# A graph network on one core: the finished tiles' VectorE work is spread over the chunk, and output rows are stored first

## The chip, the cores and the metric

The kernel runs on one core of a Trainium2 chip. The metric is the device time of one execution in microseconds; three runs of the kernel before gave 6319.76, 6322.94 and 6326.38, median 6322.94. A core has five engines that run their own instruction streams and meet at semaphores: TensorE (PE, with its weight loads PEld), VectorE (DVE), ScalarE (ACT), GpSimd (POOL) and SyncE (SP, which here only issues DMAs).

## The reference

Input are 12500 nodes with 256 features, and 200000 edges sorted by destination. Three edge passes follow one another, cut to what matters:

```
h  = relu(layernorm(x))                                  # pre-norm
x1 = x + h @ W_self.T + b + mean(h[src] by dst) @ W_neigh.T      # pass 1, SAGE
h1 = relu(layernorm(x1))
for layer in (0, 1):                                     # passes 2 and 3, GAT, 4 heads of 64
    z  = h1 @ W;  el = sum(z*al);  er = sum(z*ar)        # per head
    e  = leaky_relu(el[src] + er[dst])
    a  = exp(e - max over dst) / sum over dst            # segment softmax
    h1 = elu(sum over dst of a * z[src]  +  h1  +  b)
out = x1 + h1
```

## The kernel before

Each pass is one call of `aggregate`: "sage", "gat0" (flag `mid`) and "gat1" (flag `final`); `gat` is true in the last two. I call them the first, second and third loop. The edges are cut into 98 chunks of 2048, in order of destination. A chunk has 16 columns of 128 edges, in four quads. GpSimd gathers the source rows of a chunk by 16 indirect DMAs (`gather`, L1156) into one of three slots. ScalarE makes one-hot matrices of destinations, TensorE multiplies them with the gathered rows (`quad`, L1329), and VectorE adds the products of a quad into an accumulator in SBUF (`add`, L1513).

In the two GAT loops the rows have first to be weighted. That is the attention chain, made for chunk n+1 while chunk n is added up. Its links, with the engine:

1. `pack_el` (VectorE, L1551) copies the scores out of the gathered rows; `el_rows` (TensorE, L1384) transposes them.
2. `local_maxima` (VectorE, L1541, L1543, L1563, L1566): two scans and the ends of each column; `tile_ends` (TensorE, L1390).
3. `carries` (VectorE, L1574 to L1579) and `carry_rows` (TensorE, L1397, in the middle of quad 2).
4. `exponents` (VectorE, L1586 to L1611), then `weigh` (ScalarE, L1226), `w_cols` (TensorE, L1406) and `scale` (VectorE, L1620).

After `weigh`, ScalarE goes on with `elu_exp` (L1007, L1009), the `er` values of a later chunk (L1216), a one-hot quad and the copies of transposed one-hots (L1201). TensorE's `er_products` (L1377) of chunk n+2 need these, and stand in its order ahead of the next chunk's first quad. So `weigh` of one chunk leads through ScalarE and TensorE to `el_rows` of the next. In the second loop TensorE also has the next layer's work between them: transposes of the finished rows (L941) behind quad 0, and their products (L956) behind quad 1, ahead of `el_rows`.

Nodes whose last edge lies in an earlier chunk are finished: two tiles of 128 nodes per chunk. VectorE divides their sums (`attend`: L980, L983, L987), adds the old features (L997; in the third loop first the bias, L992), and in the second loop clears the accumulator (L1000). ScalarE takes the exponential, `elu_out` (L1014) ends the ELU in the next chunk, and in the third loop L1020 adds `x1`. SyncE loads the old features (`hin_load`, L918), stores the finished rows (`out_store`, L927), and loads `x1` (L922) or stores the next layer's rows (L935). VectorE's order in a chunk of the GAT loops is written out by hand in `chunk`; every engine works strictly in its own order.

Of the kernel before, what the change touches and what calls it, by code (L numbers as in the profile page):

```python
# [31 lines left out]
P = 128  # L32
# [9 lines left out]
NCH = -(-EDGES // CE)  # L42
# [9 lines left out]
AW = HEADS * (HD + 1)  # L52
# [11 lines left out]
PAIRS = 2  # L64
# [26 lines left out]
def gnn_kernel(nc, x, src, dst, w_neigh, w_self, b_self,  # L91
               w0, al0, ar0, b0, w1, al1, ar1, b1, out):
    ctx = ExitStack()
    with ctx:
# [143 lines left out]
        def acc_cols(tile, lo, n):  # L238
            return accf[:, bass.ds(tile * AW + lo, n)]
# [457 lines left out]
        def aggregate(name, table, gat, mid=False, final=False):  # L697
# [4 lines left out]
            s = {}  # L702
# [270 lines left out]
            def attend(dve, n, tiles, tail=False):  # L973
                V = nc.vector
                if not tail:
                    dve.wait_ge(s["rescaled"], n + 1)
                    dve.sem_inc(dve_turn, 1)
                for m in range(PAIRS):
                    sums = accf[:, bass.ds(tiles[m] * AW, AW)].rearrange("p (h d) -> p h d", h=HEADS)[:, :, HD]
                    V.tensor_scalar(node_inv[:, m * HEADS:(m + 1) * HEADS], sums, 1e-30, None,  # L980
                                    ALU.max).then_inc(s["fin_den"], 1)
                dve.wait_ge(s["fin_den"], PAIRS * n + PAIRS)
                V.reciprocal(node_inv[:, :], node_inv[:, :]).then_inc(s["fin_inv"], 1)  # L983
                dve.wait_ge(s["fin_inv"], n + 1)
                for m in range(PAIRS):
                    v = accf[:, bass.ds(tiles[m] * AW, AW)].rearrange("p (h d) -> p h d", h=HEADS)
                    V.tensor_tensor(node_a[:, m, :].rearrange("p (h d) -> p h d", h=HEADS), v[:, :, 0:HD],  # L987
                                    node_inv[:, m * HEADS:(m + 1) * HEADS].unsqueeze(2)
                                    .broadcast_to([P, HEADS, HD]), ALU.mult).then_inc(s["fin_div"], 1)
                dve.wait_ge(s["fin_hin"], 16 * PAIRS * n + 16 * PAIRS)  # L990
# [6 lines left out]
                V.tensor_tensor(node_a, node_a, node_in[:, :, :], ALU.add).then_inc(s["fin_a"], 1)  # L997
                if mid:
                    for m in range(PAIRS):
                        V.tensor_copy(acc_cols(tiles[m], 0, AW),  # L1000
                                      zero_c[:, 0:1].broadcast_to([P, AW])).then_inc(s["fin_zero"], 1)

            def elu_exp(act, n, first=False):
                act.wait_ge(s["fin_a"], n + 1)
# [6 lines left out]
            def elu_out(dve, n):  # L1011
                V = nc.vector
                dve.wait_ge(s["fin_exp"], n + 1)
                V.scalar_tensor_tensor(out=node_e[:, :, :], in0=node_e[:, :, :], scalar=-1.0, in1=node_a,  # L1014
                                       op0=ALU.add, op1=ALU.max).then_inc(s["fin_out" if mid else "fin_elu"], 1)
                if mid:
                    return
                dve.wait_ge(s["fin_elu"], n + 1)
                dve.wait_ge(s["fin_xin"], 16 * PAIRS * n + 16 * PAIRS)
                V.tensor_tensor(node_e[:, :, :], node_e[:, :, :], node_x, ALU.add).then_inc(s["fin_out"], 1)  # L1020

            with nc.Fori(0, rounds) as rnd:  # L1022
                with nc.Block() as block:

                    @block.sync
                    def _(sp):
# [52 lines left out]

                        def final_moves(n, first=False, second=False, last=False):  # L1080
                            tiles = slot_tiles(sp, PAIRS * n, (1 if last else 2) * PAIRS)
                            if not last:
                                sp.wait_ge(s["fin_a"], n + 1)
                                sp.sem_inc(sp_turn, 1)
                                if not first and not second:
                                    sp.wait_ge(s["fin_stored"], 16 * PAIRS * (n - 1))
                                    sp.sem_inc(sp_turn, 1)
                                hin_load(sp, tiles[PAIRS:])
                            if not first:
                                out_store(sp, n - 1, stored_tiles(n - 1))  # L1090
# [398 lines left out]
                    def _(dve):  # L1489
# [150 lines left out]
                        def chunk(g, c, ga=None, left=2, first=False):  # L1640
# [13 lines left out]
                            if gat:  # L1654
                                if not start:
                                    elu_out(dve, g.n + (c - 1))
                                attend(dve, n, slot_tiles(dve, PAIRS * n, PAIRS))
                            if more:
                                pack_el(g1, c1, left - 1)
                            add(g, c, 0, base[0], first)  # L1660
                            if more:
                                local_maxima(g1, c1)
                            if ahead:
# [3 lines left out]
                            add(g, c, 1, base[1], first)  # L1667
                            if more:
                                exponents(c1, n + 1)
                            if not gat:  # L1670
# [37 lines left out]
                            chunk(at(dve, ITER), c, left=TAIL - 1 - c)  # L1708
                        if gat:
                            elu_out(dve, NCH - 1)  # L1710
                        if not gat:
                            z_tails(dve, NCH - 1, slot_tiles(dve, PAIRS * (NCH - 1), PAIRS))

# [41 lines left out]
            if final:  # L1755
                with nc.Block() as block:
# [20 lines left out]
                    @block.vector  # L1777
                    def _(dve):
                        for i in range(2):
                            attend(dve, i, [DONE - 1 + i + m for m in range(PAIRS)], tail=True)  # L1780
                            elu_out(dve, i)

                return

# [100 lines left out]
```

## Time and profile before

| | |
|---|---|
| median of 3 runs | 6322.94 us |
| profiled execution, its own time | 6324.62 us |
| span, first to last instruction | 6322.7 us |
| gathers of the first loop | 158 to 2130 us |
| gathers of the second loop | 2198 to 4184 us |
| gathers of the third loop | 4258 to 6259 us |
| busy share PE / POOL / DVE / ACT | 78% / 72% / 67% / 61% |
| granted TensorE clock, 2320 to 4100 us | 1.00 |
| granted TensorE clock, 4380 to 6200 us | 0.92 |

A row of the timeline gives the start, the duration, the engine and line, the operation with what it writes and reads, and how many were merged; in brackets stands the idle time before it and what ended it. A matmul of 32-bit data shows as two records. "issue" is idle time for which the profile shows no release. In the second loop TensorE is busy 1552 of 1780 us, in the third VectorE 1506 of 1820.

### The profile page before, as it was taken

The page shows a single profiled execution, that of the slowest core. Times are in us where ns is not written, and L with a number is a line of the kernel's source. Part 1 is how long each engine was busy: PE and PEld are TensorE (multiplying, and loading weights), DVE is VectorE, ACT ScalarE, POOL GpSimd, SP SyncE. Part 2 cuts the span into 40 slices and gives each one's busy share as a digit, 9 for nine tenths or more (in the row PEclk, how much of TensorE's full clock was granted, in tenths as well). Part 3 has the DMA queues.
Part 4 walks back from the last instruction along what each step waited for, and adds up shares of the span by engine and source line. Part 5 has one row for each costly group of instructions (what it writes and reads, how often), then busy time and mean ns, then how long its engine had stood idle before and what let it go on. Part 6 is the DMA issues. An engine that isn't in the chain of part 4 may idle for free. (4 is left out here: it accounts for less than half of the span.)

```text
span 6322.7 us, 118952 instructions
## 1 busy us (share of the span) xinstructions
PE 4939.9 (78%) x24993; PEld 3842.2 (61%) x24993; DVE 4257.8 (67%) x12483; ACT 3876.2 (61%) x10738; POOL 4534.3 (72%) x4715
## 2 busy tenths in 40 slices
PE   1677777777777688888888888867888888888886
PEld 0566656666656466666666666655666666666664
DVE  6344444444444378888888877857888888888887
ACT  4555555555555367777777777746666666666664
POOL 0777777777777477777777777747777777777774
PEclk9888888888888799999999999988999999999998
DMA  7566666666666355555555555535555555555553
GB/s 220 167 176 177 178 177 175 177 177 178 177 177 176 117 138 149 150 149 150 149 149 147 150 150 148 146 98 138 148 148 145 147 148 148 144 149 148 146 147 110
DMA packets 656656, 978.53 MB, mean 155 GB/s; under 512 B 174315, under 2 KB 505706, under 8 KB 655756
## 3 DMA queue, kind: packets, MB, share of 16 engines
q0 software_dynamic: 225072, 627.70, 38.0%
q1 hardware_dynamic: 431270, 347.99, 17.6%
q14 instruction: 282, 2.31, 0.1%
q8 instruction: 32, 0.52, 0.0%
HBM read 786.14 MB, written 189.07 MB: 154 GB/s over the span
## 5 line engine op out<-in xcount | busy, mean ns | idle before, releaser
L1156 POOL DMA_INDIRECT slots<-z_tab,rec x3126 | 3034.7, 971 | 960.9 <-issue 950.6
L1329 PE MATMUL pair<-slots,onehot 128*128 128x260 f32 (+1 forms) x9408 | 2681.5, 428 | 606.7 <-DMA slots<-h_tab,rec 560.3
L1329 PEld LDWEIGHTS pair<-slots,onehot 128*128 128x128 f32 x9408 | 1855.2, 209 | 1004.8 <-issue 735.2
L1189 ACT ACTIVATE onehot<-lanes,rec 128x128 f32<-128x128 f32 x4704 | 1496.2, 390 | 1364.0 <-PE pair L1329 1351.6
L1156 POOL DMA_INDIRECT slots<-h_tab,rec x1563 | 1495.8, 957 | 479.6 <-issue 472.3
L1513 DVE SCALAR_TENSOR_TENSOR acc<-pair,rec,acc 128x260 f32 (+1 forms) x2352 | 1030.5, 478 | 677.3 <-PE pair L1329 639.1
L1620 DVE TENSOR_TENSOR slots<-slots,ps_w 128x1040 f32<-128x1040 f32 x784 | 941.5, 1222 | 104.2 <-PE ps_w L1406 91.7
L1377 PE MATMUL ps_x<-w_self_neigh,er_x 128*64 128x128 f32 x6272 | 847.5, 285 | 84.0 <-ACT w_self_neigh L1201 84.0
L1192 ACT ACTIVATE onehot<-onehot,one_c 128x512 f32<-128x512 f32 x1176 | 848.6, 722 | 38.2
L1377 PEld LDWEIGHTS ps_x<-w_self_neigh,er_x 128*64 128x64 f32 x6272 | 702.5, 142 | 204.2 <-ACT w_self_neigh L1201 157.2
L1362 PE MATMUL ps_d<-ident,onehot 128*128 128x128 f32 x1568 | 263.4, 295 | 158.5 <-ACT onehot L1192 158.2
L1362 PEld LDWEIGHTS ps_d<-ident,onehot 128*128 128x128 f32 x1568 | 198.5, 152 | 231.2 <-issue 211.0
L1216 ACT ACTIVATE er_low<-er_nodes,rec 128x4 f32 x1584 | 319.8, 284 | 17.2 <-DMA rec<-rec_tab 10.8
L1362 PE MATMUL pair<-ident,onehot 128*128 128x128 f32 x1568 | 253.8, 285 | 41.1 <-ACT onehot L1192 39.6
L1201 ACT ACTIVATE w_self_neigh<-ps_d 128x512 f32<-128x512 f32 x392 | 229.8, 586 | 71.9 <-PE ps_d L1362 68.6
L1201 ACT ACTIVATE w_self_neigh<-pair 128x512 f32<-128x512 f32 x392 | 233.8, 596 | 19.0 <-PE pair L1362 18.8
L1362 PEld LDWEIGHTS pair<-ident,onehot 128*128 128x128 f32 x1568 | 171.0, 143 | 73.6 <-issue 51.8
L1221 ACT ACTIVATE soft<-ps_x 64x128 f32<-64x128 f32 x196 | 53.3, 272 | 248.3 <-PE ps_x L1377 248.3
L1541 DVE TENSOR_TENSOR_SCAN soft<-soft,ps_c 64x128 f32<-64x128 f32 x196 | 79.3, 405 | 166.9 <-PE ps_c L1384 166.7
L845 PE MATMUL ps_d<-w_self_neigh,node_lhs 128*128 128x256 f32 x792 | 189.0, 382 | 0.7 <-ACT node_lhs L800 0.7
L1390 PE MATMUL ps_c<-ends,head_mask 64*4 64x32 f32 x392 | 44.1, 194 | 174.0 <-DVE ends L1566 173.2
L950 ACT ACTIVATE node_lhs<-ps_w 128x256 f32<-128x256 f32 x99 | 38.0, 384 | 218.0 <-PE ps_x L941 218.0
(224 smaller groups left out, 5558.8 us busy)
## 6 DMA issues: line engine op xcount, KB each, us to landing
z_tab<-node_z SPq DMA_DIRECT2D x396, 132.0 KB
node_in<-hin_tab SPq DMA_DIRECT2D x398, 128.0 KB
slots<-z_tab,rec POOLq DMA_INDIRECT x3126
node_lhs<-x_tab SPq DMA_DIRECT2D x200, 128.0 KB
out<-wz SPq DMA_DIRECT2D x199, 128.0 KB
node_in<-x_tab SPq DMA_DIRECT2D x198, 128.0 KB
x_tab<-node_in SPq DMA_DIRECT2D x198, 128.0 KB
hin_tab<-er_x SPq DMA_DIRECT2D x198, 128.0 KB
```

The source lines that it names most:

```text
L845: last = nc.tensor.matmul(ps_d[:, m * D:m * D + D], node_lhs[:, (2 * m + i) * P:(2 * m + i) * P + P], wnT[:, i, :], start=(i == 0), stop=( ...
L1156: pool.indirect_dma_start(slots[:, k, t, 0:width], None, table, bass.IndirectOffsetOnAxis(ap=rec[:, c, t:t + 1], axis=0),).then_inc(s["row ...
L1189: nc.scalar.activation(onehot[:, b, t, :], lanes[:, :], ACT.Abs, bias=rec_f[:, c, col:col + 1]).then_inc(s["wz0"], 1)
L1192: nc.scalar.activation(onehot[:, b, :, :], onehot[:, b, :, :], ACT.Relu, bias=one_c[:, 0:1], scale=-1.0).then_inc(s["onehot"], 1)
L1201: nc.scalar.activation(hotT[:, q % 2, :], turned[q % 2], ACT.Copy).then_inc(s["hot_c"], 1)
L1216: nc.scalar.activation(er_low[:, w, q, :], er_nodes[:, bass.ds((base[q] + w) * HEADS, HEADS)], ACT.Copy, scale=rec_f[:, c, col:col + 1]).t ...
L1329: last = T.matmul(banks[(QUADS * c + q) % BANKS][:, 0:cols_in], onehot[:, b, t, :], slots[:, k, q * QT + t, 0:cols_in], start=(t == 0), st ...
L1362: last = T.transpose(turned[q % 2][:, t * P:t * P + P], onehot[:, hot_buf(c, q), t, :], ident[:, :])
L1377: last = T.matmul(er_at, er_x[:, i * ROWS:(i + 1) * ROWS], hotT[:, q % 2, t * P:t * P + P], start=(i == 0), stop=(i == CT - 1))
L1513: V.scalar_tensor_tensor(out=to, in0=banks[(QUADS * c + q) % BANKS][:, 0:cols_in], scalar=rec_f[:, c, 2 * CT + 2 * q + w:2 * CT + 2 * q + ...
L1541: V.tensor_tensor_scan(out_f[:, :], pen[:, k, 0:P], el_at, left, ALU.add, ALU.max).then_inc(s[done_f], 1)
L1620: V.tensor_tensor(v, v, w.unsqueeze(3).broadcast_to([P, QT, HEADS, HD + 1]), ALU.mult).then_inc(s["scaled"], 1)
```

## The change

`attend` is cut into `divide`, `residual` and `clear`, and the `x1` addition leaves `elu_out` as `with_x1`. The first loop keeps its order. Of VectorE's instructions none is added or taken away; SyncE has some semaphore increments fewer.

```
             def final_moves(n, first=False, second=False, last=False):
                 tiles = slot_tiles(sp, PAIRS * n, (1 if last else 2) * PAIRS)
+                if not first:
+                    out_store(sp, n - 1, stored_tiles(n - 1))
                 if not last:
                     sp.wait_ge(s["fin_a"], n + 1)
                     sp.sem_inc(sp_turn, 1)
-                    if not first and not second:
-                        sp.wait_ge(s["fin_stored"], 16 * PAIRS * (n - 1))
+                    if mid and not first:
+                        sp.wait_ge(s["fin_stored"], 16 * PAIRS * n)
                         sp.sem_inc(sp_turn, 1)
                     hin_load(sp, tiles[PAIRS:])
-                if not first:
-                    out_store(sp, n - 1, stored_tiles(n - 1))
...
                 if gat:
                     if not start:
                         elu_out(dve, g.n + (c - 1))
-                    attend(dve, n, slot_tiles(dve, PAIRS * n, PAIRS))
+                    tiles = slot_tiles(dve, PAIRS * n, PAIRS)
+                    if mid:
+                        divide(dve, n, tiles)
+                        dve.wait_ge(s["fin_div"], PAIRS * n + PAIRS)
+                        dve.sem_inc(dve_turn, 1)
+                        clear(dve, tiles)
                 if more:
                     pack_el(g1, c1, left - 1)
                 add(g, c, 0, base[0], first)
+                if final and not start:
+                    with_x1(dve, g.n + (c - 1))
                 if more:
                     local_maxima(g1, c1)
+                if final:
+                    divide(dve, n, tiles)
                 if ahead:
                     er_windows(*step(g, c, 2), ga.n + c)
                 if more:
                     carries(slot(c1), n + 1)
                 add(g, c, 1, base[1], first)
+                if gat:
+                    residual(dve, n)
                 if more:
                     exponents(c1, n + 1)
```

VectorE in the second loop, before, from the end of `carries` (L1579) over the additions of quad 1 (L1513) to the first instructions of `exponents` (L1586); ISA and REGISTER_ALU rows set registers:

```order
L1579 SCALAR_TENSOR_TENSOR carry<-chain_pen,carry,ps_c 4x16
L1501 REGISTER_ALU
L1503 REGISTER_ALU
L1513 ISA
L1513 SCALAR_TENSOR_TENSOR acc<-pair,rec,acc 128x260
L1513 ISA
L1513 SCALAR_TENSOR_TENSOR acc<-pair,rec,acc 128x260
L1586 ISA scrap,edge_in<-ps_c,tile_mask 64x16
L1586 ISA edge_in 64x1
```

The same place in the changed kernel, where L1590 is the old L1579, L1524 the old L1513, L1597 the old L1586, and L1000 the old L997:

```order
L1590 SCALAR_TENSOR_TENSOR carry<-chain_pen,carry,ps_c 4x16
L1512 REGISTER_ALU
L1514 REGISTER_ALU
L1524 ISA
L1524 SCALAR_TENSOR_TENSOR acc<-pair,rec,acc 128x260
L1524 ISA
L1524 SCALAR_TENSOR_TENSOR acc<-pair,rec,acc 128x260
L993 ISA
L1000 TENSOR_TENSOR bias<-bias,node_in 128x512
L1597 ISA scrap,edge_in<-ps_c,tile_mask 64x16
L1597 ISA edge_in 64x1
```

The old features are now added between quad 1 and `exponents`; before, that stood ahead of the clearing, at the chunk's head.

VectorE in the third loop, before, between the column ends of `local_maxima` and `carries` (L1523 is `er_windows`, of a later chunk):

```order
L1563 TENSOR_SCALAR ends<-tile_mask,soft 64x16
L1566 TENSOR_SCALAR ends<-tile_mask,soft 64x16
L1520 ISA
L1522 REGISTER_ALU
L1523 TENSOR_TENSOR er_x<-er_low 128x16x4
L1574 COPY carry<-carry 4x1
```

There now (L1577 is the old L1566, L1534 the old L1523):

```order
L1577 TENSOR_SCALAR ends<-tile_mask,soft 64x16
L980 ISA
L980 TENSOR_SCALAR node_inv<-acc 128x4
L980 ISA
L980 TENSOR_SCALAR node_inv<-acc 128x4
L982 REGISTER_ALU
L983 RECIPROCAL node_inv<-node_inv 128x8
L987 ISA
L987 TENSOR_TENSOR bias<-acc,node_inv 128x256
L987 ISA
L987 TENSOR_TENSOR bias<-acc,node_inv 128x256
L1531 ISA
```

The division moved from the chunk's head to this place, between two links of the attention chain. Behind quad 1 the third loop has both its feature additions (bias, old features) ahead of `exponents`, and `x1` is added between quad 0 and `local_maxima`.

## Rows read from the trace of the kernel before

**Rows 1.** The page, part 1: engine, busy us, share of the span, xinstructions.
```profile
PE 4939.9 (78%) x24993; PEld 3842.2 (61%) x24993; DVE 4257.8 (67%) x12483; ACT 3876.2 (61%) x10738; POOL 4534.3 (72%) x4715
```

**Rows 2.** Instructions by line, GpSimd: second loop, then third (legend in the first line).
```profile
line engine op names shapes xcount | busy us, mean ns | idle before us <-releasers
L1156 POOL DMA_INDIRECT slots<-z_tab,rec x1563 | 1509.7, 966 | 479.9 <-issue 470.2 <-PE pair L1329 5.8 <-DMA rec<-rec_tab 4.0
...
L1156 POOL DMA_INDIRECT slots<-z_tab,rec x1563 | 1525.0, 976 | 481.0 <-issue 480.4 <-PE pair L1329 0.6
```

**Rows 3.** Timeline, VectorE: the score copy in chunks 2, 38 and 96, second loop.
```profile
2287.52 0.21 DVE L1551 COPY soft<-slots 128x64 f32<-128x64 f32 x1
...
3012.66 0.26 DVE L1551 COPY soft<-slots 128x64 f32<-128x64 f32 x1
...
4189.64 0.21 DVE L1551 COPY soft<-slots 128x64 f32<-128x64 f32 x1
```

**Rows 4.** Waits, 2320 to 4100 us: engine line waited for, us, times, longest.
```profile
DVE soft L1541 <- PE ps_c L1384: 130.4, 65, 2.7
```

**Rows 5.** Timeline, VectorE, one chunk of the second loop and the next one's head.
```profile
2613.06 0.41 DVE L1541 TENSOR_TENSOR_SCAN soft<-soft,ps_c 64x128 f32<-64x128 f32 x1 [1.59 <-PE ps_c L1384]
...
2614.89 0.88 DVE L1513 SCALAR_TENSOR_TENSOR acc<-pair,rec,acc 128x260 f32 x2
2615.90 0.17 DVE L1586 CUSTOM_DVE_ANT_0 scrap<-ps_c,tile_mask 64x16 f32<-64x16 f32 x1
...
2618.61 0.20 DVE L1611 TENSOR_SCALAR soft<-old,soft 64x1 f32<-64x1 f32 x1
...
2628.46 0.69 DVE L997 TENSOR_TENSOR bias<-bias,node_in 128x512 f32<-128x512 f32 x1
2629.07 0.50 DVE L1000 COPY acc<-zero_c 128x260 f32 x2
```

**Rows 6.** Timeline, TensorE and ScalarE, the same chunk.
```profile
2615.56 0.30 PE L1397 MATMUL ps_c<-carry,head_rows 4*64 4x32 f32 x2
...
2618.28 0.72 ACT L1192 ACTIVATE onehot<-onehot,one_c 128x512 f32<-128x512 f32 x1
2618.91 0.31 ACT L1226 ACTIVATE soft<-soft 64x129 f32<-64x129 f32 x1
...
2632.88 0.27 PE L1384 MATMUL ps_c<-ident,soft 128*64 128x128 f32 x1
```

**Rows 7.** Timeline, VectorE, chunk 2 of the third loop.
```profile
4341.38 0.31 DVE L980 TENSOR_SCALAR node_inv<-acc 128x4 f32 x2
...
4342.74 0.69 DVE L992 TENSOR_TENSOR node_in<-node_in,bias 128x512 f32<-128x512 f32 x1
...
4344.14 0.21 DVE L1551 COPY soft<-slots 128x64 f32<-128x64 f32 x1
...
4346.49 0.14 DVE L1574 COPY carry<-carry 4x1 f32<-4x1 f32 x1 [0.18 <-PE ps_c L1390]
...
4347.79 0.17 DVE L1586 CUSTOM_DVE_ANT_0 scrap<-ps_c,tile_mask 64x16 f32<-64x16 f32 x1
```

**Rows 8.** Timeline, TensorE and ScalarE, chunks 2 and 3 of the third loop.
```profile
4344.79 0.27 PE L1384 MATMUL ps_c<-ident,soft 128*64 128x128 f32 x1
...
4350.80 0.30 ACT L1226 ACTIVATE soft<-soft 64x129 f32<-64x129 f32 x1
...
4362.44 0.27 PE L1384 MATMUL ps_c<-ident,soft 128*64 128x128 f32 x1
```

**Rows 9.** Timeline, end of the third loop: last gather, then VectorE in its last two chunks.
```profile
6258.23 0.95 POOL L1156 DMA_INDIRECT slots<-z_tab,rec  x1 [0.30 <-issue]
...
6266.62 0.21 DVE L1551 COPY soft<-slots 128x64 f32<-128x64 f32 x1
...
6287.64 0.88 DVE L1513 SCALAR_TENSOR_TENSOR acc<-pair,rec,acc 128x260 f32 x2
...
6294.14 0.69 DVE L1020 TENSOR_TENSOR wz<-wz,node_lhs 128x512 f32<-128x512 f32 x1
```

More of the change, by code:

```diff
@@ L971, in z1_copies, with divide @@
                                          ps_m[m][:, D + HEADS:D + 2 * HEADS], ACT.Copy).then_inc(s["fin_zc"], 1)
-            def attend(dve, n, tiles, tail=False):
+            def divide(dve, n, tiles, tail=False):
                 V = nc.vector
@@ L989, in attend, with residual @@
                                     .broadcast_to([P, HEADS, HD]), ALU.mult).then_inc(s["fin_div"], 1)
+            def residual(dve, n):
+                V = nc.vector
                 dve.wait_ge(s["fin_hin"], 16 * PAIRS * n + 16 * PAIRS)
@@ L997, in attend, with clear @@
                 V.tensor_tensor(node_a, node_a, node_in[:, :, :], ALU.add).then_inc(s["fin_a"], 1)
+            def clear(dve, tiles):
+                V = nc.vector
+                for m in range(PAIRS):
+                    V.tensor_copy(acc_cols(tiles[m], 0, AW),
+                                  zero_c[:, 0:1].broadcast_to([P, AW])).then_inc(s["fin_zero"], 1)
+            def attend(dve, n, tiles, tail=False):
+                divide(dve, n, tiles, tail)
+                residual(dve, n)
                 if mid:
-                    for m in range(PAIRS):
-                        V.tensor_copy(acc_cols(tiles[m], 0, AW),
-                                      zero_c[:, 0:1].broadcast_to([P, AW])).then_inc(s["fin_zero"], 1)
+                    clear(dve, tiles)
             def elu_exp(act, n, first=False):
@@ L1015, in elu_out, with with_x1 @@
                                        op0=ALU.add, op1=ALU.max).then_inc(s["fin_out" if mid else "fin_elu"], 1)
-                if mid:
-                    return
+            def with_x1(dve, n):
+                V = nc.vector
                 dve.wait_ge(s["fin_elu"], n + 1)
@@ L1081, in final_moves @@
                             tiles = slot_tiles(sp, PAIRS * n, (1 if last else 2) * PAIRS)
+                            if not first:
+                                out_store(sp, n - 1, stored_tiles(n - 1))
                             if not last:
@@ L1084, in final_moves @@
                                 sp.sem_inc(sp_turn, 1)
-                                if not first and not second:
-                                    sp.wait_ge(s["fin_stored"], 16 * PAIRS * (n - 1))
+                                if mid and not first:
+                                    sp.wait_ge(s["fin_stored"], 16 * PAIRS * n)
                                     sp.sem_inc(sp_turn, 1)
                                 hin_load(sp, tiles[PAIRS:])
-                            if not first:
-                                out_store(sp, n - 1, stored_tiles(n - 1))
                             if final:
@@ L1656, in chunk @@
                                     elu_out(dve, g.n + (c - 1))
-                                attend(dve, n, slot_tiles(dve, PAIRS * n, PAIRS))
+                                tiles = slot_tiles(dve, PAIRS * n, PAIRS)
+                                if mid:
+                                    divide(dve, n, tiles)
+                                    dve.wait_ge(s["fin_div"], PAIRS * n + PAIRS)
+                                    dve.sem_inc(dve_turn, 1)
+                                    clear(dve, tiles)
                             if more:
@@ L1660, in chunk @@
                             add(g, c, 0, base[0], first)
+                            if final and not start:
+                                with_x1(dve, g.n + (c - 1))
                             if more:
                                 local_maxima(g1, c1)
+                            if final:
+                                divide(dve, n, tiles)
                             if ahead:
@@ L1667, in chunk @@
                             add(g, c, 1, base[1], first)
+                            if gat:
+                                residual(dve, n)
                             if more:
@@ L1710, in _ @@
                             elu_out(dve, NCH - 1)
+                        if final:
+                            with_x1(dve, NCH - 1)
                         if not gat:
@@ L1781, in _ @@
                             elu_out(dve, i)
+                            with_x1(dve, i)
                 return
```

## The prediction
> **What bounds the kernel now.** I read the busy shares first: no engine is near 100% [rows 1], so the bound is a pace or a chain. Then the gathers, one line of GpSimd per loop [rows 2]. In both GAT loops almost all its idle time is "issue", the same 0.3 us between one gather and the next; for TensorE, which frees its slots, it waited 5.8 and 0.6 us in all. So GpSimd runs at its own pace: (1509.7 + 479.9)/1563 = 1.273 us a gather in the second loop, 1.283 in the third, times 16 = 20.4 and 20.5 us a chunk. An undisturbed gather is the 0.95 with 0.30 ahead of it [rows 9], which makes 20.0.
>
> Is the rest far below that pace? The score copy marks a chunk on VectorE [rows 3]. Over the first 36 chunks shown it comes every (3012.66 - 2287.52)/36 = 20.14 us, over all 94 every (4189.64 - 2287.52)/94 = 20.23. The first number is below GpSimd's pace, so there the rest was behind and catching up, by its own limit; only later did it have to wait for rows. The second loop therefore has two bounds 0.2 to 0.3 us apart, and everything hangs on what sets 20.14.
>
> VectorE does not set it: it waits up to 2.7 us per chunk for the transposed scores, 130 us in 65 chunks [rows 4]. I follow the chain around once. L1541 starts when L1384 releases it, at 2613.06 [rows 5]. `exponents` starts at 2615.90: the quad-1 additions end at 2614.89 + 0.88 = 2615.77, and TensorE's L1397 ends at 2615.56 + 0.30 = 2615.86 [rows 6], so both end just before it. L1611 ends at 2618.81, `weigh` starts at 2618.91; the one-hot ahead of it on ScalarE lets it go at the same moment (2618.28 and some 0.63) [rows 5, 6]. From `weigh` ScalarE and TensorE work back to back to the next L1384 at 2632.88, 13.97 us. The turn is 6.2 us from L1384 to `weigh` plus 13.97: 20.1 to 20.2, the 20.14. The reader is to see that L997, L1000 and the division, at the chunk's head, stand ahead of VectorE's wait and cost nothing there.
>
> In the third loop TensorE lacks the next layer's work, and the chain turns faster: L1384 to L1384 takes 4362.44 - 4344.79 = 17.65 us [rows 8], of which 11.64 follow `weigh`. That loop is GpSimd's.
>
> **The change part by part.** *Second loop, feature addition moved.* One instruction per chunk leaves the cover of the wait for L1384 and stands now between quad 1 and `exponents`, a place with 0.13 us to spare on VectorE (2615.77 to 2615.90). It takes 0.69 us, and the next instruction started 0.61 us behind its start [rows 5]. So `exponents` is late by 0.61 - 0.1 = 0.5 to 0.69 us; I take 0.55, near the step seen. What is late next is `weigh`, and with it all that ScalarE and TensorE do back to back until the next L1384. The one-hot's tie hides nothing: it makes `weigh` no earlier, and no later. New turn: 20.14 + 0.55 = 20.69, over GpSimd's 20.4. Against the 20.23 had, 94 x 0.46 = 43 us. With 0.5 it is 94 x 0.41 = 39, with 0.69 94 x 0.60 = 56; if half of it hides somewhere, 94 x 0.18 = 17.
>
> *Second loop, clearing.* It now waits for the division directly. Behind it on VectorE stand the score copy and quad 0, and all three have the wait for L1384 in front of the next link (1.59 us in the chunk shown, [rows 5]): nothing. Were that cover gone, a pause of 0.2 us would cost 98 x 0.2 = 20 us.
>
> *Third loop.* The score copy and quad 0 come earlier, by `x1`, division and additions. That gains nothing while TensorE has its own quads 0 and 1 ahead of L1384. In exchange the division, 4342.74 - 4341.38 = 1.36 us, stands between `local_maxima` and `carries`, where 0.18 us were idle [rows 7]: 1.2 us more. Both additions, 4344.14 - 4342.74 = 1.40 us, stand ahead of `exponents`: 2.6 in all, with a pause or two for semaphores 2.7. The turn becomes 17.65 + 2.7 = 20.35. Its pace was (6266.62 - 4344.14)/94 = 20.45, from the score copies in chunks 2 and 96 [rows 7, 9]. So the chain comes up to GpSimd's pace and stays 0.1 us under it: no loss, with nothing in hand. Bounds: if only the additions count, 19.05, far below; if both come whole with 0.3 us of pauses, 17.65 + 3.06 = 20.7, and 94 x 0.25 = 24 us. The `x1` addition falls into VectorE's wait for L1384.
>
> *Ends.* After the last gather the last two chunks run without GpSimd: quad 0 of the last one starts at 6287.64, behind all of the finished tiles' work, and the last `x1` ends at 6294.83 [rows 9]. Now quad 0 comes first and the divisions fall between quads that wait for TensorE; I take 2 us off, between 0 and the 3.6 us that stood ahead of quad 0. The second loop's end has the same length as before.
>
> *SyncE.* Its DMAs are the same, two rows each. In the second and third loop the store goes ahead of the load of old features, whose release (the feature addition) is now half a chunk later; behind it wait the `z` store or the `x1` load. All are wanted in the next chunk, some 20 us off: nothing. If one were late, it would be a wait on VectorE ahead of the feature addition, which no row shows today.
>
> Sum, for the profiled execution: 43 + 0 - 2 = 41 us; span 6322.7 and 1.9 around it, 6324.6 + 41 = 6366. That execution is 1.7 us over the median, so 6364.
>
> The Trainium skill, "Perfetto Trace Analysis", section "Identifying the Most-Contended Engine", says to find the engine with the highest occupancy and improve that. By occupancy it is TensorE, 78% [rows 1], whose work the change leaves alone, and the sum would be 0. That is the first rival; the row on `exponents` speaks against it.
>
> **The rivals.** *No change.* The busiest engines keep their work, GpSimd's pace holds, and the late `exponents` is absorbed. For it: in chunks that wait for rows the chain has 20.4 - 20.14 = 0.26 us in hand, and two paths meet at `weigh`. Against: after `weigh` there is no slack, and 0.55 is twice what is in hand. Time 6323, with the ends' gain 6321.
>
> *Faster.* GpSimd is the bound, and its gathers are stretched by something that now falls elsewhere: the mean is 966 and 976 ns, not 950, so (16 + 26) ns x 1563 = 25 + 41 = 66 us is all there is to win [rows 2]. If the second loop's chain gave way and half of this went, 6323 - 33 - 2 = 6288. Against: the same VectorE instructions remain, and the second loop's chain must hold 20.0. The Trainium skill, "SBUF — State Buffer", section "Who interferes with whom", says that copies and tensor_scalar of VectorE in a 2-port mode block GpSimd, which then can't write descriptors. The longer gathers agree with it; no row here tells which VectorE instruction does it, and it gives no direction for moved ones.
>
> *Both chains bind.* The third loop's turn goes over GpSimd's pace too, because division, bias and addition come whole and each waits for a semaphore: 20.7 to 20.9 instead of 20.45, 94 x 0.25 to 0.45 = 24 to 42 us on top: 6364 + 33 = 6397. It decides as soon as the turn grows by more than 2.8 us. For it: three dependent links in a row. Against: idle 0.18 us and the quad-0 additions that now end early.
>
> **How the numbers follow.** A difference of 0.2%, 12.6 us, is about what a measurement of this kernel can tell from no change. Forecast (second loop slower, third as it was) 0.65; its own range 6335 to 6385, from 17 us with half hidden to 56 with the whole 0.69, and some us from the third loop. Both chains 0.12. No change 0.13. Faster 0.10. Slower by over 0.2% is 0.77, of the first two. The range goes from 6316, in the case of no change, which leaves out the faster case, to 6402, in the middle of the case of both.
>
> **What would show it.** In the second loop: score copies every 20.6 to 20.8 us, GpSimd waiting for TensorE's quads (now 5.8 us in all) by tens of us, and `exponents` starting directly behind the moved addition, with `weigh` 0.10 us behind its end and 13.97 us from there to L1384. In the third: `weigh` to L1384 still 11.6, L1384 to `weigh` near 8.7. I am wrong if the second loop keeps 20.2 us a chunk although the addition stands ahead of `exponents`, or if its L1384 comes earlier than 13.9 us after `weigh`.

## The result and the profile after

The changed kernel takes 6367.0 us (median of five executions, 6360.2 to 6410.3), 1.0081 times the kernel before (interval 1.0058 to 1.0103, five executions of each). The execution with the profile is the slowest of the five: 6410.3 us, 85.7 more than the profiled one of before (6324.6). The other four stand between 6360 and 6369. Most lines stand 11 lower in the changed kernel: L1395 is the score transposition that was L1384, L1237 the exponential (`weigh`, L1226), L1562 the score copy (L1551), L1552 the first scan (L1541), L1597 the start of `exponents` (L1586); the feature addition is L1000 (L997).

Where the 85.7 us are, from the score copies of chunks 2, 38 and 96 of the second loop and 2 and 96 of the third (timeline, VectorE: start, us, instruction), against [rows 3, 7, 9]:

```profile
2282.12 0.28 DVE L1562 COPY soft<-slots 128x64 f32<-128x64 f32 x1
...
3027.07 0.20 DVE L1562 COPY soft<-slots 128x64 f32<-128x64 f32 x1
...
4224.72 0.21 DVE L1562 COPY soft<-slots 128x64 f32<-128x64 f32 x1
...
4377.52 0.32 DVE L1562 COPY soft<-slots 128x64 f32<-128x64 f32 x1
...
6350.69 0.21 DVE L1562 COPY soft<-slots 128x64 f32<-128x64 f32 x1
```

The second loop's 94 chunks take 1942.6 us, 20.67 each, for 1902.1 and 20.23: +40.5. The third loop's take 1973.2, 20.99 each, for 1922.5 and 20.45: +50.7. Up to the second loop's first copy above it gains 5.4, of which 4.5 stand already at the end of the first loop's gathers (2125.1 us for 2129.6), in code that the change leaves alone; the passage to the third loop gains 1.7, the end (span 6408.4) loses 1.6. That is the 85.7.

The second loop first. GpSimd's gathers in both loops (lines, as in [rows 2]): it now waits for TensorE's quads, 35.0 and 41.0 us, where it waited 5.8 and 0.6. So in both loops something behind it sets the pace.

```profile
L1167 POOL DMA_INDIRECT slots<-z_tab,rec x1563 | 1504.8, 963 | 505.3 <-issue 466.4 <-PE pair L1340 35.0 <-DMA rec<-rec_tab 3.9
...
L1167 POOL DMA_INDIRECT slots<-z_tab,rec x1563 | 1523.7, 975 | 517.6 <-issue 476.6 <-PE pair L1340 41.0
```

One chunk of the second loop, in order of time (timeline, all engines, other rows left out; in brackets the idle time before and what ended it), against [rows 5, 6]:

```profile
3113.68 0.27 PE L1395 MATMUL ps_c<-ident,soft 128*64 128x128 f32 x1
3114.09 0.41 DVE L1552 TENSOR_TENSOR_SCAN soft<-soft,ps_c 64x128 f32<-64x128 f32 x1 [2.22 <-PE ps_c L1395]
...
3116.12 0.88 DVE L1524 SCALAR_TENSOR_TENSOR acc<-pair,rec,acc 128x260 f32 x2
3116.92 0.68 DVE L1000 TENSOR_TENSOR bias<-bias,node_in 128x512 f32<-128x512 f32 x1
3117.52 0.16 DVE L1597 CUSTOM_DVE_ANT_0 scrap<-ps_c,tile_mask 64x16 f32<-64x16 f32 x1
...
3119.51 0.72 ACT L1203 ACTIVATE onehot<-onehot,one_c 128x512 f32<-128x512 f32 x1
3120.22 0.20 DVE L1622 TENSOR_SCALAR soft<-old,soft 64x1 f32<-64x1 f32 x1
...
3120.51 0.31 ACT L1237 ACTIVATE soft<-soft 64x129 f32<-64x129 f32 x1 [0.28 <-DVE soft L1622]
...
3134.48 0.27 PE L1395 MATMUL ps_c<-ident,soft 128*64 128x128 f32 x1
```

The reader is to see L1000 between the quad-1 additions and L1597, the exponential waiting 0.28 us for VectorE's last row (before, the one-hot let it go at the same time), and 13.97 us from it to the next L1395, exactly as before. The part from L1395 to the exponential has a median of 6.64 us for 6.26. At the head VectorE waits longer for what it waited for before: `DVE soft L1552 <- PE ps_c L1395` is 247.4 us in 88 chunks, for [rows 4]'s 130.4 in 65.

The third loop repeats a pattern of six chunks (its body holds six): 21.1, 20.8, 22.2, 21.5, 20.4, 20.3 us. Here a long chunk, and one of 20.3 three chunks later (timeline, TensorE and ScalarE):

```profile
5227.89 0.31 ACT L1237 ACTIVATE soft<-soft 64x129 f32<-64x129 f32 x1 [1.90 <-DVE soft L1622]
5228.35 0.24 PE L1417 MATMUL ps_w<-ident,soft 64*128 64x64 f32 x1 [1.89 <-ACT soft L1237]
...
5234.54 3.45 PE L1388 MATMUL ps_x<-w_self_neigh,er_x 128*64 128x128 f32 x16
...
5241.54 0.27 PE L1395 MATMUL ps_c<-ident,soft 128*64 128x128 f32 x1
...
5292.08 0.31 ACT L1237 ACTIVATE soft<-soft 64x129 f32<-64x129 f32 x1 [1.83 <-DVE soft L1622]
...
5298.33 1.96 PE L1388 MATMUL ps_x<-w_self_neigh,er_x 128*64 128x128 f32 x16
...
5303.84 0.27 PE L1395 MATMUL ps_c<-ident,soft 128*64 128x128 f32 x1
...
5312.34 0.31 ACT L1237 ACTIVATE soft<-soft 64x129 f32<-64x129 f32 x1 [1.78 <-DVE soft L1622]
```

In the second the way from the exponential to L1395 is 11.76 us, and on to the next exponential 8.50: a turn of 20.26. In the first it is 13.65, and the same 16 products of L1388 take 3.45 us instead of 1.96. The granted clock, as a share of TensorE's full 2.4 GHz, in this place (windows: length, busy us of PE, PEld, DVE, ACT and POOL, granted clock, DMA share and GB/s):

```profile
5223.90:5230.80 6.90, 4.72 (x30) 3.35 (x28) 6.57 (x21) 4.88 (x16) 5.38 (x6) 1.00 0.66 186
5230.80:5237.60 6.80, 6.38 (x30) 5.34 (x28) 4.78 (x9) 3.63 (x9) 4.97 (x7) 0.50 0.42 111
5237.60:5244.40 6.80, 6.15 (x30) 4.43 (x29) 3.86 (x14) 4.63 (x12) 4.49 (x5) 1.00 0.48 135
```

TensorE's clock is at 1.2 GHz for a stretch in which it works almost without pause (6.38 of 6.80 us), behind one in which it was busy 4.72 of 6.90 us and waited 1.89 for the exponential, and returns to 2.4. I call such a stretch halved. The kernel before has them too, and as many: 307 us of its 94 chunks of the third loop, 304 of the changed kernel's. But before, only 5 of these microseconds lie between an exponential and the next score transposition; in this execution all 304 do. Before, they lie between the score transposition (L1384) and the exponential (L1226), which is on the chain as well. One such chunk and the next, which has none (windows, then timeline):

```profile
5204.90:5211.60 6.70, 6.66 (x22) 4.78 (x23) 4.81 (x21) 1.86 (x5) 4.93 (x6) 0.50 0.68 190
...
5202.81 0.27 PE L1384 MATMUL ps_c<-ident,soft 128*64 128x128 f32 x1 [0.96 <-DVE soft L1551]
...
5211.64 0.29 ACT L1226 ACTIVATE soft<-soft 64x129 f32<-64x129 f32 x1
...
5224.48 0.27 PE L1384 MATMUL ps_c<-ident,soft 128*64 128x128 f32 x1 [0.93 <-DVE soft L1551]
...
5231.04 0.30 ACT L1226 ACTIVATE soft<-soft 64x129 f32<-64x129 f32 x1
```

That way takes 8.83 us with the halved stretch and 6.56 without; over the loop the means are 8.68 (44 chunks) and 6.45 (48). So the stretches lengthened the old chain too, by 2.2 us, but it had 2.8 us a chunk in hand (20.45 less the 17.65 of [rows 8]). That was the question for the experiments: is the halved clock the cause, and is it always so?

### The profile page after: what moved, and what is told of

It reads as the page before. It is cut to its first block and busy times, and to the rows that moved or that the text cites. A ratio compares the mean times of both kernels' runs of the same rounds, so it can differ in the third digit from the quotient of the medians.

```text
span 6408.4 us, 118881 instructions
## 1 busy us (share of the span) xinstructions
PE 4929.9 (77%) x24993; PEld 3849.4 (60%) x24993; DVE 4235.1 (66%) x12483; ACT 3891.0 (61%) x10738; POOL 4524.0 (71%) x4715
## 5 line engine op out<-in xcount | busy, mean ns | idle before, releaser
L1340 PE MATMUL pair<-slots,onehot 128*128 128x260 f32 (+1 forms) x9408 | 2616.2, 420 | 602.2 <-DMA slots<-h_tab,rec 558.6
L1340 PEld LDWEIGHTS pair<-slots,onehot 128*128 128x128 f32 x9408 | 1819.3, 205 | 987.8 <-issue 728.8
L1524 DVE SCALAR_TENSOR_TENSOR acc<-pair,rec,acc 128x260 f32 (+1 forms) x2352 | 1032.0, 478 | 970.4 <-PE pair L1340 943.0
L1388 PE MATMUL ps_x<-w_self_neigh,er_x 128*64 128x128 f32 x6272 | 891.3, 295 | 99.2 <-ACT w_self_neigh L1212 99.2
L1631 DVE TENSOR_TENSOR slots<-slots,ps_w 128x1040 f32<-128x1040 f32 x784 | 941.6, 1222 | 8.3 <-PE ps_w L1417 1.8
L1388 PEld LDWEIGHTS ps_x<-w_self_neigh,er_x 128*64 128x64 f32 x6272 | 739.6, 148 | 227.2 <-ACT w_self_neigh L1212 173.6
L1373 PE MATMUL pair<-ident,onehot 128*128 128x128 f32 x1568 | 268.2, 297 | 74.6 <-ACT onehot L1203 74.4
L1552 DVE TENSOR_TENSOR_SCAN soft<-soft,ps_c 64x128 f32<-64x128 f32 x196 | 80.8, 412 | 312.4 <-PE ps_c L1395 307.7
L1417 PE MATMUL ps_w<-ident,soft 64*128 64x64 f32 x196 | 48.0, 245 | 220.8 <-ACT soft L1237 220.8
L1237 ACT ACTIVATE soft<-soft 64x129 f32<-64x129 f32 x196 | 60.9, 311 | 239.5 <-DVE soft L1622 239.5
L1417 PEld LDWEIGHTS ps_w<-ident,soft 64*128 64x128 f32 x196 | 26.6, 136 | 294.5 <-issue 294.5
```

The costliest lines, as they stand in the source:

```text
L1340: last = T.matmul(banks[(QUADS * c + q) % BANKS][:, 0:cols_in], onehot[:, b, t, :], slots[:, k, q * QT + t, 0:cols_in], start=(t == 0), st ...
L1373: last = T.transpose(turned[q % 2][:, t * P:t * P + P], onehot[:, hot_buf(c, q), t, :], ident[:, :])
L1388: last = T.matmul(er_at, er_x[:, i * ROWS:(i + 1) * ROWS], hotT[:, q % 2, t * P:t * P + P], start=(i == 0), stop=(i == CT - 1))
L1417: T.transpose(w_at, wrow[:, 0:P], ident[0:ROWS, 0:ROWS]).then_inc(s["w_cols"], 1)
L1524: V.scalar_tensor_tensor(out=to, in0=banks[(QUADS * c + q) % BANKS][:, 0:cols_in], scalar=rec_f[:, c, 2 * CT + 2 * q + w:2 * CT + 2 * q + ...
L1552: V.tensor_tensor_scan(out_f[:, :], pen[:, k, 0:P], el_at, left, ALU.add, ALU.max).then_inc(s[done_f], 1)
```

## The experiments

The chips differ by a few microseconds, so each ratio is against the kernel before on the same chip (6320 to 6325 us).

**Only the second loop changed.** In the third loop VectorE's order is the old one; SyncE's new order stays here and in all that follow.

```
 if gat:  elu_out(...)
+         if final: with_x1(...); attend(dve, n, tiles)
...
-if final and not start: with_x1(...)
-if final: divide(dve, n, tiles)
-if gat: residual(dve, n)
+if mid: residual(dve, n)
```

> The second loop as in the changed kernel, the third loop's VectorE order as before (the new SyncE order stays). Theory A: the whole loss is the feature addition on the second loop's chain, 0.43 us a chunk over 94 chunks = 40 us, so 6363 us (6358 to 6368), and all executions agree within about 10 us since the third loop is the old one. Rival B: the loss is the third loop's, and this kernel stays at 6320 to 6330. Score copies of the second loop every 20.65 us by A, 20.23 by B.

Measured 6358.1 us (6354.7 to 6366.2), ratio 1.0060 (1.0047 to 1.0074): +38. Score copies every 20.63 us in the second loop, 20.48 in the third. A holds: the second loop's share is some 38 to 40 us, and the five executions lie within 12 us of each other, where A had some 10.

**Only the third loop changed.**

```
-if mid: divide(...); ...; clear(dve, tiles)
+if mid: attend(dve, n, tiles)
...
-if gat: residual(dve, n)
+if final: residual(dve, n)
```

> The second loop as before, the third loop as in the changed kernel. Theory A: the gathers' pace still sets the third loop, so 6320 to 6328 us. Rival B: the longer chain (20.35 us a chunk at the full TensorE clock) decides where the granted clock halves between an exponential and the next score transposition; in the profiled execution that made 20.99 us a chunk against 20.45. By B executions of this kernel lie anywhere from 6320 to 6373 us, spread by 20 us or more, and one in five or more stands near the upper end.

6341.6 us (6322.7 to 6372.1 in eleven executions), 1.0035 (1.0019 to 1.0050). Rival B holds: the third loop costs between nothing and 50 us, and each execution has its own sum. Two of the eleven stand near the upper end (6367.8 and 6372.1), a little under B's one in five. A single timing of this kernel says little.

**The changed kernel again.**

> The changed kernel itself once more, for a second trace. If the first trace's third loop (20.99 us a chunk) was only where the halved clock fell, an execution near 6365 us has a third loop of 20.4 to 20.6 us a chunk, with the same second loop (20.65), and its halved stretches lie outside the stretch from the exponential to the next score transposition. If the longer third loop belongs to every execution, this trace shows 20.9 to 21.0 again and the time is near 6410.

Neither: 6393.7 us (6388.8 to 6399.5, four executions), 1.0117 (1.0101 to 1.0132), 27 us over the first median. The trace shows why: one execution holds both kinds of third loop. Score copies 36 and then 48 chunks apart, from chunk 11 on (timeline, VectorE):

```profile
4561.47 0.22 DVE L1562 COPY soft<-slots 128x64 f32<-128x64 f32 x1
...
5298.56 0.22 DVE L1562 COPY soft<-slots 128x64 f32<-128x64 f32 x1
...
6308.95 0.22 DVE L1562 COPY soft<-slots 128x64 f32<-128x64 f32 x1
```

These 36 chunks take 20.47 us each. The 48 behind them take 21.05, in the same six-chunk pattern as above. The windows of the two stretches (columns as before):

```profile
4561.40:5298.50 737.10, 579.49 (x3243) 433.56 (x3242) 605.76 (x1692) 473.51 (x1296) 561.02 (x579) 0.98 0.53 148
5298.50:6308.90 1010.40, 823.06 (x4322) 618.66 (x4321) 807.70 (x2257) 631.41 (x1728) 754.64 (x775) 0.92 0.51 144
```

Same code, other granted clock: 5 halved stretches in the 36 chunks at 0.98, 24 in the 48 at 0.92. How an execution gets from one pattern into the other stays open.

**The addition under the wait.** The second loop's feature addition goes behind the quad-0 additions, where VectorE waits; third loop old.

```
 add(g, c, 0, base[0], first)
+if mid: residual(dve, n)
...
 add(g, c, 1, base[1], first)
-if mid: residual(dve, n)
```

> As the kernel with only the second loop changed, but that loop's feature addition stands right behind the adds of quad 0, where VectorE waits 2.7 us for TensorE's score transposition. Theory A (the addition costs because it stands between the score transposition and the exponential): the 40 us come back, 6318 to 6328 us, score copies every 20.2 to 20.3. Rival C (it is the division and clearing at the head, or the new order of SyncE, that costs): stays at 6355 to 6368.

6317.6 us (6312.4 to 6328.3), 0.9997 (0.9988 to 1.0006): all 40 us come back, as A said; C falls. VectorE (timeline):

```profile
2954.30 0.68 DVE L1000 TENSOR_TENSOR bias<-bias,node_in 128x512 f32<-128x512 f32 x1
2956.06 0.41 DVE L1552 TENSOR_TENSOR_SCAN soft<-soft,ps_c 64x128 f32<-64x128 f32 x1 [1.07 <-PE ps_c L1395]
```

The same 0.68 us, and still 1.07 of waiting behind it. Division and clearing at the head and SyncE's new order are in this kernel, so they cost nothing that these executions could show (the interval ends at 0.06%, 4 us).

**A second operation of that size**, in the first kernel of this section.

```
+if mid: tensor_tensor(node_in, node_in, node_in, ALU.max)  # then_inc fin_res
 wait fin_div
-if final: wait fin_res
+wait fin_res
 tensor_tensor(node_a, node_a, node_in, ALU.add)
```

> As the kernel with only the second loop changed (6358 us, score copies of its second loop every 20.68 us), with one more VectorE operation of the same size before the second loop's feature addition: each feature tile is replaced by the maximum of itself and itself, which alters no value. Theory A (VectorE's time between the score transposition and the exponential is on the chain, and the chain sets the pace): the whole operation, 0.68 us and about 0.1 of pause, is now paid, since the slack of the gathers is used up: 0.7 to 0.8 x 94 = 64 to 74 us, so 6422 to 6432 us, score copies every 21.3 to 21.5 us. Rival (the first loss came from somewhere else, SyncE's order or the clearing at the head): 6355 to 6380.

6469.0 us (6458.9 to 6477.4), 1.0226 (1.0212 to 1.0239): some 106 more than with one (143.9 over the kernel before, for 38.3), where I expected 64 to 74. The direction is A's, the size was too small. Score copies every 21.67 us, 1.04 over the 20.63. From score transposition to exponential it is 7.43 us for 6.64, the expected 0.79. The rest: the granted clock of the second loop is no longer 1.00 (window from 2320 to 4130 us),

```profile
2320.00:4130.00 1810.00, 1524.53 (x8509) 1186.64 (x8508) 1411.52 (x3999) 1217.65 (x3670) 1301.84 (x1343) 0.97 0.51 140
```

with 130 us halved, all of them between exponential and score transposition, which takes 0.24 us more in the mean. These two make the 1.04; where the 8 us beyond 94 x 1.04 lie stays open. TensorE's wait for the exponential is 100.8 us in 83 chunks, where it was 33.1 in 88 with one operation. So the halved clock came together with a longer wait of TensorE into a loop that had none; that the wait brings it is tested further down, in the third loop.

**The third loop without the moved division.** Second loop old.

```
 if gat:  ...
+         if final: divide(dve, n, tiles)
...
 local_maxima(g1, c1)
-if final: divide(dve, n, tiles)
```

> The second loop as before; in the third loop only the addition of the first block's features (behind quad 0) and the two output additions (behind quad 1) stand apart, the division stays at the head. Theory A (the third loop pays where its chain, 20.3 us a chunk with the changed order at the full TensorE clock, has halved stretches on it): without the division the chain is 1.4 us shorter, 18.9 at the full clock and 19.6 with 0.7 for halved stretches, below the gathers' 20.45: 6316 to 6326 us, the executions within 8 us of each other. Rival D (each operation put between score transposition and exponential costs by its size, whatever the pace): half of the 22 us that the whole third loop's change cost here, 6330 or so, with a spread of 20 us or more.

6311.3 us (6307.3 to 6315.6), 0.9977 (0.9968 to 0.9986): no loss and no spread, as A said, and 14 us faster, which neither said. The waits of VectorE from 4500 to 6200 us:

```profile
DVE soft L1562 <- DMA slots<-z_tab,rec: 142.9, 82, 2.4
```

In 82 of some 83 chunks the score copy waits for gathered rows, 1.7 us in the mean: the chain is ahead of GpSimd by that much, and 218 us of halved clock cost nothing. By the trace some 4 of the 14 us lie ahead of the third loop's chunk 2, where VectorE has its old order, 3 at the end, and 7 in a pace of 20.38 for 20.45.

**A shorter chain in the second loop**, on the kernel with the addition under the wait.

```
-if t == 2 and between: between()              # quad()
+if t == (1 if mid and q == 2 else 2) and between: between()
+if mid: add(g, c, 1, base[1], first)          # ahead of local_maxima
...                                            # er_windows now behind carries
```

> As the kernel with the second loop's feature addition under the wait for the score transposition (6317.6 us), and in the second loop three more steps off the chain: the adds of quad 1 ahead of the local maxima, the destination-score window behind the carries, and TensorE's carry product after the first tile of quad 2 and no longer after the second. Theory A: the chain from score transposition to exponential falls from 6.15 to about 5.7 us and the turn from 20.15 to 19.7, below the gathers' 20.0; score copies every 20.0 to 20.1 instead of 20.25, so 14 to 23 us less: 6294 to 6304 us. Rival: the gathers set the 20.25 already (they stretch beside VectorE's copies), and it stays at 6314 to 6320.

6333.1 us (6319.9 to 6342.8), 1.0012 (1.0003 to 1.0021). A falls: the median from L1395 to the exponential stays 6.17 us. VectorE is done earlier, ScalarE is not (timeline):

```profile
2954.28 1.28 ACT L1200 ACTIVATE onehot<-lanes,rec 128x128 f32<-128x128 f32 x4 [1.71 <-PE pair L1340]
2955.47 0.20 DVE L1622 TENSOR_SCALAR soft<-old,soft 64x1 f32<-64x1 f32 x1
2955.59 0.72 ACT L1203 ACTIVATE onehot<-onehot,one_c 128x512 f32<-128x512 f32 x1
2956.22 0.29 ACT L1237 ACTIVATE soft<-soft 64x129 f32<-64x129 f32 x1
```

L1622 ends at 2955.67, the exponential starts at 2956.22, right behind the one-hot ahead of it in ScalarE's queue, which had waited for TensorE's quad. Two paths of the same length meet there: lengthening one costs at once, shortening one gives nothing. The rival's 6314 to 6320 isn't met either: against the kernel before on its chip this one stands some 10 us worse than the one that it starts from (8.0 above and 2.3 below). Its trace has five halved stretches of 3.4 us in a second loop that had none, all between L1395 and the exponential, and VectorE waits 51.5 us for the weights (L1631, 2400 to 4100 us); whether these are the 10 us stays open.

**Both remedies**: the addition under the wait in the second loop, the division at the head in the third.

> The second loop with the feature addition under the wait for the score transposition, the third loop with the division at the head and the output and feature additions apart, SyncE in the new order. Theory A (each loop then runs at the gathers' pace, the chains below it): 6303 to 6313 us, below the kernel before by 8 to 18 us; score copies every 20.2 us in the second loop and 20.4 in the third. Rival: the two gains were within what chips and executions differ by, and it stays within 6 us of the kernel before.

6308.9 us (6306.9 to 6313.6), 0.9982 (0.9973 to 0.9991): faster than both kernels, 12 us below the one before, as A said. Score copies every 20.19 us in the second loop and 20.44 in the third.

**TensorE's wait filled.** The kernel with only the third loop changed, and in its wait for the exponential 12 transpositions that nobody reads.

```
+def filled_w_cols():
+    if final:
+        for _ in range(12): T.transpose(ps_w[:, P:2 * P], ident[:, :], ident[:, :])
+    w_cols(...)
-quad(g, c, 3, nth, (lambda: w_cols(...)) ...)
+quad(g, c, 3, nth, filled_w_cols ...)
```

> As the kernel with only the third loop changed (6322.7 to 6372.1 us in 11 executions, median 6341.6), with 12 transpositions of the identity more per chunk on TensorE in the third loop, written where nobody reads, in the 1.85 us that TensorE waits for the exponential. If the halved clock causes the third loop's loss (theory A) and follows from TensorE's pauses there, the granted clock in the third loop rises from 0.92 to 0.98 or more, the score copies come every 20.4 to 20.5 us, and the executions stand at 6318 to 6328 us, within 10 us of each other. If the loss is VectorE's longer order by itself (rival D), the times stay at 6322 to 6372 whatever the clock. If the clock does not rise, the run decides nothing.

6309.4 us (6307.2 to 6314.3), 0.9982 (0.9973 to 0.9991). From 4500 to 6200 us without the filling (third loop only changed), and with it (a window, and a row of the waits):

```profile
4500.00:6200.00 1700.00, 1399.17 (x7365) 1050.70 (x7363) 1375.01 (x3849) 1074.57 (x2941) 1275.66 (x1316) 0.92 0.52 146
PE ps_w L1417 <- ACT soft L1237: 151.5, 82, 2.1
```

```profile
4500.00:6200.00 1700.00, 1426.09 (x8500) 1100.73 (x8499) 1400.72 (x3925) 1096.64 (x3001) 1292.65 (x1337) 0.99 0.53 148
PE ps_w L1417 <- ACT soft L1237: 43.4, 83, 0.8
```

The second row of each is TensorE's wait for the exponential: 1.85 us a chunk without the filling, 0.52 with it. More work on TensorE, and 32 us less: the clock goes from 0.92 to 0.99, loss and spread are gone. VectorE's order is the changed one, so D falls. The time is 9 us below A's range, which neither theory said.

**The filling in the old third loop** (on the kernel with the addition under the wait).

> The kernel with the second loop's feature addition under the wait and the old order in the third loop (6317.6 us), with the same 12 transpositions per chunk on TensorE in the third loop. Theory A: the old third loop is at the gathers' pace either way, the halved stretches lie beside its slack, so the filling alone gives nothing: 6310 to 6320 us. Rival: the filling itself is worth 10 us whatever VectorE's order, 6303 to 6309.

6385.5 us (6379.8 to 6406.5), 1.0107 (1.0092 to 1.0122): neither. The filling alone is no gain, so the rival falls, but my 0 was wrong as well. VectorE's waits for the weights, without and with it, and with it TensorE's wait ahead of the score transposition (4500 to 6200 us):

```profile
DVE slots L1631 <- PE ps_w L1417: 59.7, 36, 2.1
```

```profile
DVE slots L1637 <- PE ps_w L1417: 185.1, 80, 3.5
PE ps_c L1395 <- DVE soft L1568: 118.3, 80, 2.6
```

In the old order TensorE reaches that place after the exponential and has no wait to fill; the 12 transpositions delay the weights. TensorE's wait lies ahead of the score transposition (102.7 us in 76 chunks without the filling), it isn't filled, and the clock stays at 0.92. By the rows the filling took from what the chain had in hand: the shortest way from the exponential to L1395 is 12.95 us, for 11.64, and the halved stretches ahead of the exponential (6.45 us from L1395 to it in the mean without one, 8.54 with a whole one) now show in the pace, 21.20 us a chunk for 20.52. How much each of the two adds is not shown.

**The filling in the whole changed kernel.**

> The changed kernel, both loops, with the 12 transpositions per chunk in the third loop. Theory A: only the second loop's 38 to 40 us are left, on the 6309 us of the filled third loop: 6345 to 6352 us, all executions within 15 us (without the filling 6360 to 6410). Rival: the changed kernel's spread comes from elsewhere and stays, 6360 to 6400.

6349.9 us (6348.7 to 6351.0), 1.0046 (1.0032 to 1.0060), as A said. There is no halved stretch in the third loop's 94 chunks, which take 20.32 us each; the second loop's take 20.65, near the 20.67 without the filling. The kernel's spread is 2.3 us, where the changed kernel's was 50.

The third loop's 94 chunks together, halved us from the clock records of each trace. The rest of the halved time lies between the score transposition and the exponential:

| kernel | us per chunk | halved, us | of it between exponential and score transposition |
|---|---|---|---|
| before (2.8 us in hand) | 20.45 | 307 | 5 |
| changed, first trace | 20.99 | 304 | 304 |
| changed, second trace | 20.77 | 218 | 218 |
| only the third loop changed | 20.75 | 300 | 300 |
| only the third loop changed, division at the head (1.7 us in hand) | 20.38 | 218 | 69 |
| only the third loop changed, wait filled | 20.39 | 20 | 20 |
| changed, wait filled | 20.32 | 0 | 0 |
| addition under the wait, old third loop | 20.52 | 266 | 2 |
| that, filled | 21.20 | 311 | 5 |
| both remedies | 20.44 | 250 | 15 |

By these rows neither the halved time nor its place alone says what is lost: a stretch costs where the chain has less in hand than the stretch adds to it.

## Why the prediction was right, and where it was not

*Second loop, feature addition:* right in place, mechanism and size. Forecast 20.69 us a chunk and 43 us; measured 20.67 and 40.5, and 38 alone. The 13.97 behind the exponential came out to the hundredth. GpSimd waits for the quads by tens of us, as it said. Only GpSimd's own pace was put somewhat high, at 20.4: with the addition under the wait this loop's chunks come every 20.17 us, and the score copy then waits for rows in 61 of 84 chunks. With 20.69 over both, that changed nothing.

The 0 that the prediction drew from the Trainium skill, "Perfetto Trace Analysis", section "Identifying the Most-Contended Engine", is not what the trace shows: the chain sets the second loop's pace, though TensorE is busy only 1282 of the 1500 us from 2600 on, and an instruction of VectorE's made it longer. That page judges TensorE not by its matmul share, which the prediction took, but by its weight loads, 61% in [rows 1], so that GpSimd with 72% would be the engine; the change leaves its work alone too, and the 0 stays the same.

*Clearing and SyncE:* 0 and 0, and so it is, within the 4 us that the experiment could show.

*Ends:* forecast -2, and the sign was wrong: from the score copy of chunk 96 to the end it is 57.7 us for 56.1, and 56.9 where the third loop has no halved stretch. The -5.4 and -1.7 elsewhere are no terms of the prediction; 4.5 of them lie in the first loop, which is the same code, and show how far two executions differ.

*Third loop:* here the prediction failed. Its step was "the chain comes up to GpSimd's pace and stays 0.1 us under it: no loss". The turn was right, at the full clock: 20.35 forecast, 20.26 measured in the chunk shown, with 11.76 and 8.50 for 11.6 and 8.7, and 20.32 in the mean where the wait is filled. But I took one chunk for the mean. The granted clock falls to half in this loop, before as after (0.92 from 4500 to 6200 us). Before, a stretch cost the chain 2.2 us, and it had 2.8 a chunk to spare; I did not ask what the stretches would do once it had 0.1. One of 6.8 us behind an exponential makes the way to the next score transposition 1.1 to 1.9 us longer (12.83 to 13.66 us for 11.74 in the mean of the chunks without, first trace); one of 3.4 us there, in the kernel with only the third loop changed, 0.1 (11.82 for 11.71). So the third loop costs from nothing to 50 us: 50.7 in the profiled execution, some 36 in the second four (73.9 over the kernel before, less the 38.3 of the second loop alone), some 6 in the median of the first five (44.1 less 38.3).

*The sum:* without the third loop it is 40.5 - 5.5 = 35 by the trace, 38 by the first experiment; the median is 44 over the kernel before, and 41 was forecast. The agreement is partly luck: the second loop came 2.5 to 5 us cheaper than forecast, and the third loop, left at 0, added some 6 in the median of these five executions, where the next four have some 36. In the second set of executions the rival *both chains bind* (6397) is nearer than the forecast, though its reason, semaphore pauses, is not what happened.

*No change* falls with the first experiment. *Faster* fails for this kernel, but its bound was not empty: with both chains out of the way the kernel is 12 us faster. Its gathers take 963 and 974 ns in the mean for 966 and 976, some 8 us of the 66, and the two loops' 94 chunks are 5.6 us shorter by the trace. Where the rest comes from is not shown: 4.3 us lie ahead in the first loop, 4.4 at the end.

## What to carry to other kernels

Where a cross-engine chain sets the pace, an operation put between two of its links costs its full time; put under a wait ahead of the chain, it costs nothing, so look for the bracketed wait before choosing the place. When a chain is to come close to another pace, compare the mean turn with the halved-clock stretches in it, not one chunk at the full clock: what the chain has in hand must cover a stretch. If a kernel's executions differ by tens of us, put their halved stretches beside the chain before explaining the median.

## What was not expected of the hardware

TensorE's clock halved again and again in a loop where TensorE is busy 81% of the time (1382 of the 1700 us from 4500 on, first trace) and its longest listed wait is 1.9 us; twelve transpositions in that wait, which cut it from 1.85 to 0.52 us a chunk in the kernel with only the third loop changed, raised the granted clock of the loop from 0.92 to 0.99. In the old order, where TensorE's wait lies elsewhere, the same transpositions left it at 0.92, though TensorE was busy 1479 of 1700 us. The Trainium skill, "TensorE: Matmul & The Clock Gate", section "A second HAM failure mode: psum-queue depth-cycling", tells of a bf16 kernel in which short idle times of TensorE between groups of matmuls let the clock swing between its levels. The trace agrees for 32-bit work, with pauses of 1.9 us.

Where the halved stretches lie repeats with the loop's body of six chunks for hundreds of microseconds. In the second trace of the changed kernel it changed once, near 5298 us, and then held for the 48 chunks to the end.
